# Three turns of a transformer kernel: split into fp16 halves first, then turned, in place of turned in f32 and then split

### What does this kernel compute?

```python
# x: 3125 x 256 f32; four mixing layers, then an edge sum and experts
for i in range(4):
    h = layernorm(x, ln1_g[i], ln1_b[i])                   # z1
    q = softmax(split(h @ Wq) * scale, axis=-1)            # q, 8 heads of 32
    k = softmax(split(h @ Wk) * scale, axis=-2)
    v = split(h @ Wv)
    context = einsum('bhnd,bhne->bhde', k, v)
    x = x + (q @ context) @ Wo + bo
    h = layernorm(x, ln2_g[i], ln2_b[i])                   # z2
    x = x + gelu(h @ W1[i] + b1[i]) @ W2[i] + b2[i]        # 256 -> 1024 -> 256
```

### What does the change do?

Each token-major tile is split first: ScalarE copies the f32 tile to fp16 (high), VectorE writes the rest (low), both into a token-major buffer TB of 5 x 512 fp16. TensorE then turns the four 125 x 128 blocks of a tile by fp16 products into one PSUM bank, and ScalarE evicts all four in one copy of 128 x 500. ZN2 becomes a view of TB, and z2 is written to ZN. In the streams, ScalarE's high copy stands two units ahead of the turn and VectorE's low part one unit ahead; a turn now waits for the low half of its own tile, where it waited for the f32 tile and for the low half of the tile two before. A few semaphores are merged.

```diff
+            def turn(j):                                   # TensorE
+                for k in range(2 * KD):
+                    ins = pe.transpose(turned(j)[:, k, :], TB[:, j, k * 128:(k + 1) * 128], IDH[0:P, 0:P])
+                return ins
             def z1_t(g, n0, j):
                 n = n0 + j
-                pe.wait_ge(z1_done, T + n + 1)
+                pe.wait_ge(t1_lo, n + 1)
                 if j >= 2:
-                    pe.wait_ge(t1_lo, n - 1)
-                for h in range(KD):
-                    ins = pe.transpose(PT[j % 2][:, h * P:(h + 1) * P], ZN[:, j, h * 128:(h + 1) * 128], ID[0:P, 0:P])
-                ins.then_inc(t1_mm, 1)
+                    pe.wait_ge(t1_out, n - 1)
+                turn(j).then_inc(t1_mm, 1)
...
-            def z1_hi(g, n0, j):                           # ScalarE; q and z2 alike
-                act.wait_ge(t1_mm, n0 + j + 1)
-                act.activation(Z1H[:, :, ds((g * TG + j) * P, P)], halves(PT[j % 2][:, 0:2 * P]),
-                               ACT.Copy).then_inc(t1_hi, 1)
+            def z1_hi(n0, j):
+                act.wait_ge(z1_done, T + n0 + j + 1)
+                act.activation(TB[:, j, 0:D], ZN[:, j, :], ACT.Copy).then_inc(t1_hi, 1)
+            def z1_out(g, n0, j):
+                act.wait_ge(t1_mm, n0 + j + 1)
+                act.activation(Z1T[:, :, ds((g * TG + j) * P, P)], turned(j), ACT.Copy).then_inc(t1_out, 1)
...
+                    if not first and not final and u + 2 in T1_AT:          # ScalarE, ahead of unit u
+                        z1_hi(T + (it - 1) * TG, u + 2 - T1_AT[0])
                     if not first and not final and u in T1_AT:
-                        z1_hi(g - 1, T + (it - 1) * TG, u - T1_AT[0])
+                        z1_out(g - 1, T + (it - 1) * TG, u - T1_AT[0])
+                    if not last and u + 2 in TQ_AT:
+                        q_hi(it + 1, u + 2 - TQ_AT[0])
                     if not last and u in TQ_AT:
-                        q_hi(it + 1, u - TQ_AT[0])
+                        q_out(it + 1, u - TQ_AT[0])
                     unit(it, u)
                 unit(it, 2 * NF)
                 for j in range(TG * (not last)):
                     z2_hi(it + 1, j)
+                for j in range(TG * (not last)):
+                    z2_out(it + 1, j)
...
-            def z1_low(g, n0, j):                          # VectorE; q and z2 alike
+            def z1_low(n0, j):
                 dve.wait_ge(t1_hi, n0 + j + 1)
-                cols = ds((g * TG + j) * P, P)
-                dve.tensor_tensor(Z1L[:, :, cols], halves(PT[j % 2][:, 0:2 * P]), Z1H[:, :, cols],
-                                  ALU.subtract).then_inc(t1_lo, 1)
+                dve.wait_ge(z1_done, T + n0 + j + 1)
+                dve.tensor_tensor(TB[:, j, D:2 * D], ZN[:, j, :], TB[:, j, 0:D], ALU.subtract).then_inc(t1_lo, 1)
...
-                    if not first and not final and u in T1_AT:              # VectorE, ahead of unit u - 1
-                        z1_low(g - 1, T + (it - 1) * TG, u - T1_AT[0])
-                    if not last and u in TQ_AT:
-                        q_low(it + 1, u - TQ_AT[0])
+                    if not first and not final and u + 1 in T1_AT:
+                        z1_low(T + (it - 1) * TG, u + 1 - T1_AT[0])
+                    if not last and u + 1 in TQ_AT:
+                        q_low(it + 1, u + 1 - TQ_AT[0])
...
+    Z2_LOW = ((0, 1, 2), (3, 4), (), (), ())
                 for j in range(TG):                        # VectorE, the products with W2
                     x2(g, it, j)
-                    if j == TG - 1 and not last:
-                        z2_low(it + 1, j)
+                    if not last:
+                        for i in Z2_LOW[j]:
+                            z2_low(it + 1, i)
...
-                    if j < TG - 1 and not last:
-                        for i in T2_AT[j]:
-                            z2_low(it + 1, i)
...
                 for j in range(TG):                        # VectorE, start of a layer
                     q_norm(l * G, j)
-                for j in range(TG):
-                    q_low(l * G, j)
+                    if j >= 1:
+                        q_low(l * G, j - 1)
+                q_low(l * G, TG - 1)
```

More of the change, by code:

```diff
@@ L101, in build @@
         Z1H = ZB[:, 0:KD * N].rearrange("p (k n) -> p k n", k=KD)
+        Z1T = ZB[:, 0:2 * KD * N].rearrange("p (k n) -> p k n", k=2 * KD)
         Z1L = ZB[:, KD * N:2 * KD * N].rearrange("p (k n) -> p k n", k=KD)
@@ L129, in build @@
         ZN = sb("ZN", [P, TG, D], f32)
-        ZN2 = sb("ZN2", [P, TG, D], f32)
+        TB = sb("TB", [P, TG, 2 * D], f16)
+        ZN2 = TB[:, :, :].bitcast(f32)
         Z2B = sb("Z2B", [128, 2 * KD * NG], f16)
         Z2H = Z2B[:, 0:KD * NG].rearrange("p (k n) -> p k n", k=KD)
+        Z2T = Z2B[:, :].rearrange("p (k n) -> p k n", k=2 * KD)
         Z2L = Z2B[:, KD * NG:2 * KD * NG].rearrange("p (k n) -> p k n", k=KD)
@@ L182, in build @@
         QTH = QTB[:, 0:KD * NG].rearrange("p (k n) -> p k n", k=KD)
+        QTT = QTB[:, :].rearrange("p (k n) -> p k n", k=2 * KD)
         QTL = QTB[:, KD * NG:2 * KD * NG].rearrange("p (k n) -> p k n", k=KD)
@@ L293, in build @@
         bo_mm = sem("bo_mm")
-        bv_done = sem("bv_done")
         rows_done = sem("rows_done")
@@ L298, in build @@
         t1_mm = sem("t1_mm")
+        t1_out = sem("t1_out")
         t1_hi = sem("t1_hi")
@@ L376, in build @@
         pw_done = sem("pw_done")
-        yz_done = sem("yz_done")
-        tok_done = sem("tok_done")
         e_flags = sem("e_flags")
@@ L396, in build @@
         tq_mm = sem("tq_mm")
+        tq_out = sem("tq_out")
         tq_hi = sem("tq_hi")
@@ L402, in build @@
         t2_mm = sem("t2_mm")
+        t2_out = sem("t2_out")
         t2_hi = sem("t2_hi")
@@ L438, in halves, with turned @@
             return b.rearrange("p (k c) -> p k c", k=KD)
+        def turned(j):
+            return PT[j % 2][:, :].bitcast(f16)[:, 0:512].rearrange("p (k c) -> p k c", k=2 * KD)[:, :, 0:P]
         x_t = A["x"].rearrange("(t p) d -> p t d", p=P)
@@ L573, in _ @@
                                     pattern=[[1, P]], channel_multiplier=-1))
+            made = n[0]
             pool.memset(OH[:, :, :], 0.0).then_inc(const_done, 1)
@@ L634, in _ @@
             pool.iota(ROW[:, :, RW - 2:RW].bitcast(f32), [[P, T], [0, 1]], base=-N, channel_multiplier=1,
-                      allow_small_or_imprecise_dtypes=True).then_inc(tok_done, 1)
-            pool.wait_ge(tok_done, 1)
+                      allow_small_or_imprecise_dtypes=True).then_inc(pool_chain, 1)
+            pool.wait_ge(pool_chain, made + 1)
             pool.wait_ge(route_done, 1)
@@ L729, in q_hi, with q_out, z2_out @@
             def q_hi(it, j):
+                act.wait_ge(qn_done, it * TG + j + 1)
+                act.activation(TB[:, j, 0:D], QS[:, j, :], ACT.Copy, scale=QS_).then_inc(tq_hi, 1)
+            def q_out(it, j):
                 act.wait_ge(tq_mm, it * TG + j + 1)
-                act.activation(QTH[:, :, j * P:(j + 1) * P], halves(PT[j % 2][:, 0:2 * P]), ACT.Copy,
-                               scale=QS_).then_inc(tq_hi, 1)
+                act.activation(QTT[:, :, j * P:(j + 1) * P], turned(j), ACT.Copy).then_inc(tq_out, 1)
             def z2_hi(it, j):
+                act.wait_ge(z2_done, it * TG + j + 1)
+                act.activation(TB[:, j, 0:D], ZN[:, j, :], ACT.Copy).then_inc(t2_hi, 1)
+            def z2_out(it, j):
                 act.wait_ge(t2_mm, it * TG + j + 1)
-                act.activation(Z2H[:, :, j * P:(j + 1) * P], halves(PT[j % 2][:, 0:2 * P]),
-                               ACT.Copy).then_inc(t2_hi, 1)
+                act.activation(Z2T[:, :, j * P:(j + 1) * P], turned(j), ACT.Copy).then_inc(t2_out, 1)
             def unit(it, u):
@@ L796, in _ @@
             for g in range(G):
+                for j in range(TG):
+                    z1_hi(g * TG, j)
                 for c in range(HQ):
@@ L800, in _ @@
                     for j in Z1_AT[c]:
-                        z1_hi(g, g * TG, j)
+                        z1_out(g, g * TG, j)
             head(0)
@@ L826, in layer @@
                 q_exp(l * G)
-                for j in range(TG):
-                    q_hi(l * G, j)
+                for j in range(TG + 1):
+                    if j < TG:
+                        q_hi(l * G, j)
+                    if j >= 1:
+                        q_out(l * G, j - 1)
                 for j in range(TG):
                     z2_hi(l * G, j)
+                for j in range(TG):
+                    z2_out(l * G, j)
                 q_exp(l * G + 1)
@@ L837, in layer @@
                 for j in range(TG * (not final)):
-                    z1_hi(G - 1, T + (l * G + G - 1) * TG, j)
+                    z1_hi(T + (l * G + G - 1) * TG, j)
+                for j in range(TG * (not final)):
+                    z1_out(G - 1, T + (l * G + G - 1) * TG, j)
             with act.Fori(0, L - 1) as l:
```

(57 more changed lines are left out.)

### What did one profiled run look like?

How to read it: one execution, slowest core, us unless ns; L and a number is a source line. 1 busy time by engine, 2 the same in 40 slices (tenths; PEclk the granted TensorE clock), 3 DMA queues, 4 the chain that set the end, 5 groups by cost and what they waited for, 6 DMA issues and landing times.

```text
span 1814.5 us, 36066 instructions
## 1 busy us (share of the span) xinstructions
PE 1478.3 (81%) x11875; PEld 1197.3 (66%) x11875; DVE 1243.7 (69%) x3713; ACT 770.4 (42%) x1702; POOL 685.8 (38%) x821
## 2 busy tenths in 40 slices
PE   4876789899787989989799899788999847249996
PEld 4654667788565878766677778457888737237774
DVE  7458778786567878757678785668777465426775
ACT  6554345553233434434144453324454302236663
POOL 2001434445200444440034445003555330447887
PEclk9999899999897999989799999889999975569998
DMA  5002412112110222221011112101222513154541
GB/s 127 1 24 81 146 47 57 54 55 64 54 49 4 59 57 58 59 82 48 2 45 56 53 56 71 38 1 38 63 61 68 87 29 119 36 153 138 150 110 27
DMA packets 70819, 114.62 MB, mean 63 GB/s; under 512 B 20290, under 2 KB 50822, under 8 KB 70648
## 3 DMA queue, kind: packets, MB, share of 16 engines
q0 software_dynamic: 33936, 68.55, 13.9%
q1 hardware_dynamic: 36712, 43.97, 8.3%
HBM read 97.25 MB, written 17.78 MB: 63 GB/s over the span
## 4 chain that ended last, share of the span: by engine, by line
PE 53%; DVE 18%; issue 9%; ACT 6%; POOL 2%; DVEq 1%; DMA 1%; SPq 0%; POOLq 0%; ACTq 0%
PE PA L1574 24%; PE PH L1574 15%; PE PC L1821 3%; ACT HFB L750 2%; DVE HLB L1527 2%; PE PC L1673 1%; POOL dispatched L641 1%; DVE ZN L951 1%; PE PT L1710 1%; PE PC L1803 1%; DVE HLB L1126 1%; PE PA L1953 1%; PE PT L1644 1%; ACT HHB L747 1%; PE PT L1731 1%
## 5 line engine op out<-in xcount | busy, mean ns | idle before, releaser
L611 POOL DMA_INDIRECT GB<-node_table,IB x400 | 392.1, 980 | 91.2 <-issue 73.3
L1574 PE MATMUL PH<-Z2B,W1H 128*128 128x250 f16 (+2 forms) x1536 | 348.0, 315 | 31.7 <-DVE Z2B L1117 17.9
L609 POOL TENSOR_TENSOR PPAD<-PPAD 128x1 f32<-128x1 f32 x200 | 48.0, 240 | 678.1 <-PE PC L1821 667.8
L1574 PE MATMUL PA<-W2H,HHB 128*125 128x256 f16 (+1 forms) x928 | 253.4, 273 | 1.0
L1574 PE MATMUL PA<-W2H,HLB 128*125 128x256 f16 (+1 forms) x928 | 252.9, 273 | 0.0
L1574 PE MATMUL PA<-W2L,HHB 128*125 128x256 f16 (+1 forms) x928 | 252.9, 273 | 0.0
L1574 PE MATMUL PH<-Z2B,W1L 128*128 128x375 f16 (+2 forms) x768 | 241.0, 314 | 0.0
L1574 PEld LDWEIGHTS PH<-Z2B,W1H 128*128 128x128 f16 x1536 | 141.5, 99 | 120.4 <-ACT HFB L750 33.2
L747 ACT ACTIVATE HHB<-PH,B1C 128x375 f16<-128x375 f32 (+1 forms) x320 | 168.0, 525 | 76.2 <-PE PH L1574 75.0
L736 ACT ACTIVATE Z2B<-PT 128x250 f16<-128x250 f32 x100 | 34.5, 379 | 375.9 <-PE PT L1731 375.6
L1126 DVE TENSOR_TENSOR HLB<-HFB,HHB 128x375 f16<-128x375 f32 (+1 forms) x320 | 151.6, 482 | 27.0 <-ACT HFB L750 26.5
(11 more groups left out here) (307 smaller groups left out, 3505.9 us busy)
## 6 DMA issues: line engine op xcount, KB each, us to landing
AB<-in_L_ffn_w SPq DMA_DIRECT2D x8, 1024.0 KB, 9.8
ZB<-in_L_ffn_w SPq DMA_DIRECT2D x8, 1024.0 KB, 8.7
GB<-node_table,IB POOLq DMA_INDIRECT x400, 2.8
SW<-in_L_mix_W SPq DMA_DIRECT2D x4, 1024.0 KB, 7.9
HHB<-in_L_mix_W SPq DMA_DIRECT2D x4, 1024.0 KB, 6.1
dispatched<-OH POOLq DMA_DIRECT2D x16, 249.9 KB, 5.9
QTB<-dispatched SPq DMA_DIRECT2D x8, 451.5 KB
X<-in_x SPq DMA_DIRECT2D x5, 560.0 KB
```

The costliest lines, as they stand in the source:

```text
L609: pool.tensor_tensor(PPAD[:, 2 + q:3 + q], PPAD[:, 0:1], PPAD[:, 1:2], ALU.add)
L611: pool.indirect_dma_start(out=GB[:, s, i, :], out_offset=None, in_=TAB, in_offset=bass.IndirectOffsetOnAxis(ap=IB[:, 2 * q + i:2 * q + i + ...
L1574: ins = pe.matmul(o, st(a, c), mv(b, c), start=(start and n == 0), stop=(stop and n == 3 * k - 1), **kw)
```

### How fast was the old version?

| | before |
|---|---|
| median of 3 executions | 1816.25 us |
| the profiled execution, its time | 1816.26 us |
| its span | 1814.5 us |
| PE busy | 1478.3 us (81%) |
| DVE busy | 1243.7 us (69%) |
| ACT busy | 770.4 us (42%) |
| chain that ended last, by engine | PE 53%, DVE 18%, issue 9%, ACT 6% |

### Did it help?

Run time went up by 4.3%.

The changed kernel takes 1892.03 us (median of 4, 1889.49 to 1893.5) against 1812.93 us for the kernel before, measured beside it: a ratio of 1.0434, 95% interval 1.0403 to 1.0466, slower by 79 us. The prediction was 1836 us with a range of 1812 to 1864.

A forecast was written before the change was run, and what follows sets the result against it. The prediction took TensorE as nearly full in a body, interrupted by waits on VectorE. Costs of 30 us (z1 turns) and 6 us (ScalarE), less gains of 10 and 6 us, gave +20 us: 1836 us, range 1812 to 1864.

The forecast's parts named there:

- the sum's main term: Units of the twelve bodies with a z1 turn: first turn waits for its low half, 2.5 us each, 30 us cost.
- TensorE gains nothing from four fp16 products in place of two f32 ones: Turns on TensorE: two f32 products hold it 0.22 us, four fp16 ones estimated the same, so almost no gain.
- ScalarE gets about 0.5 us more on each of ten tiles: Beside a body's units: high copy plus double-size eviction bring ScalarE to TensorE's load or over; about 6 us cost.
- Gains of 10 us at the edge of bodies and 6 us at the start of layers: Next body no longer waits for z2's low half, 0.5 us x 20; q's low halves go between norms, 1.5 us x 4.
- The strongest way to the other side: In the bodies: late z1 turn only moves waiting TensorE would meet later, both gains hold; about 1802 us, chance of faster 0.13.

### Why was the prediction wrong: the mechanism was named, its price and its reach were not?

The forecast was 1836 us, slower by 20; measured was 1892 us, slower by 79. The main cause is the order in which the three streams meet in the new scheme, not the added work: with the same instructions and five places in the streams moved, the kernel took 1824.4 us against the changed kernel's 1892.0. (Moved were z1's turns, two units later, the high copies with them, q's turns, one unit later, the low halves of z2, behind the reductions of q, and one block of squares in the opening, ahead of the high copies.)

The step that failed is the sum's main term, 30 us for a later z1 turn in twelve bodies: those bodies' units lost 42.1 us, and only about 19 of these are idle time of TensorE. The other 23 are its own work at a lower granted clock, which the forecast left out. Two stages that it put at nothing, the opening and the products with W2, lost 16.5 and 11.1 us more, and the units of the other bodies 12.6. The gains were 9 us where 16 were forecast. These pieces are from the spans of the two traces, which differ by 75 us.

- **TensorE gains nothing from four fp16 products in place of two f32 ones (forecast: 0.22 us either way).** Right. In the changed kernel a turn of four fp16 blocks that began at 783.01 let the next product start at 783.23, as the f32 pair had from 726.48 to 726.70.
- **The first z1 turn comes about 2.5 us later, and twelve bodies pay 2.5 us each, 30 us.** The delay was right (from 0.46 to 2.98 us behind the f32 tile). The price was the step that failed: the units of those twelve bodies lost 42.1 us (265.7 to 307.8). The forecast took a wait for its own length. TensorE was busy there for 249.0 us where it had been for 225.8; with the five places moved it did the same products as in the changed kernel in 223.0 us, at a clock of 1.00. The clock had been below 1.00 in three of the twelve bodies and was so in all of them after the change, at 0.86 to 0.94. Behind the longer wait, 3.63 us in one body, the granted clock fell from 1.00 to 0.54 for about six microseconds, and TensorE ran mostly at 1.2 GHz. With VectorE's one-hot alone moved out from in front of the low half, TensorE waited 3.7 us in that body in three pieces of at most 2.6 us, the clock stayed at 1.00 and the units took 23.7 us in place of 26.1; the kernel took 1872.7 us. With z1's turns two units later it took 1866.0. The Trainium skill, in "TensorE: Matmul & The Clock Gate", Part 1, lists two rates for this clock, 1.2 GHz for an idle or cold engine and 2.4 GHz for a busy one. The traces agree, with 0.54 behind the wait over a stretch that is nearly all at the lower rate, and 1.00 in undisturbed units. The wait need not show in the total where the clock had fallen already: the third body of a layer had a 5.0 us wait before (3.4 us of it VectorE's own, for nothing that the profile shows), ran its units in 26.7 us, and after the change takes 26.2.
- **ScalarE gets about 0.5 us more on each of ten tiles, 6 us in all.** Too low. Its busy time grew by 145 us. In the last layer, where only q is turned beside the units, these went from 17.0 to 18.9 us a body; extra ScalarE copies alone, in the kernel before, brought 18.6 us, and 33 us over the kernel. The forecast saw ScalarE at TensorE's load beside the units and charged little for the tie. In that body ScalarE was then busy for 17.75 of 18.9 us, and the two waited for each other in turn (0.8 and 1.1 us in four pieces each). Order decides a part of this cost as well: with the five places moved, ScalarE's work was the same and the body took 18.2 us. By the Trainium skill, "VectorE: DVE Perf Modes", the section on the TRN2 errata, a ScalarE operation out of PSUM takes 172 cycles plus one per element of a row, at 1.2 GHz; worked out for 500 elements that is an estimate of 560 ns. The trace of the changed kernel has means of 586 to 621 ns for the three evictions.
- **ScalarE's high copy in front of the units.** Not seen. It stands two units ahead of the turn and waits for z1, and the Gelu of unit 1 waits behind it. With z1's turns two units later and the copy left in its place, TensorE waited 2.5 us for that Gelu in the body looked at, and the kernel took 1869.1 us. No run prices this apart from the late low half.
- **The opening.** Left out of the sum, and it lost 16.5 us. Five high copies that wait for z1 stood in front of ScalarE's squares for the histogram. With one block of squares put ahead, 9 us came back (the kernel took 1878.8 us). The other 7 are open; TensorE's waits for the turns of z1 there are 16.3 us where they were 7.1. The lower clock of this stage (0.73) is not what cost it: with z1's turns later it was 1.00 and the stage took 254.9 us (253.7 after the change), and with the extra ScalarE copies in the kernel before it was 0.73 and the stage took 237.8 (237.2 before).
- **The stage of the products with W2.** Left out too, and it lost 11.1 us: the low halves of z2 stood ahead of q's reductions. With them behind the reductions, among the five places moved, the stage took 358.4 us (357.9 before).
- **Gains of 10 us at the edge of bodies and 6 us at the start of layers.** Smaller: 6.7 us at the edges (26.9 to 20.2, and 20.2 to 20.3 in every run with the new scheme), and 2.4 us at the layers (320.7 to 318.3). The second is not clear of scatter, since runs in which that stretch was not altered had 318.3 to 322.2. The wait at a body's first unit now ends with one ScalarE eviction (6.5 us in 15 waits, against 17.9 in 19 for a copy and a subtraction).
- **The strongest way to the other side, that later waiting absorbs the z1 delay.** It did not; TensorE was the full engine in the units (18.6 of 21.0 us busy before, in one body), so a delay at unit 3 stayed to the end of the body.

The parts don't add. Moving z1's turns gave back 26 us, the opening 13, the one-hot 19, but with z1's wait gone the clock fell at q's instead (2.2 us, clock 0.93 over the body, in nine of the twelve). What is left with the five places moved is 14 us over the kernel before (10 us by the spans of the two traces): the opening holds 6.1, the other bodies' units 7.5 and the attention products 7.4, against 6.6 won in the z1 bodies and 6.7 at the edges. For the attention products the trace of that kernel shows ScalarE at the root: VectorE's sum that TensorE waits for (13.0 us, against 3.0 before) stands behind the last Gelus. That ScalarE's work is behind the units' part is likely from the copies, but was not tested in that kernel.

### What carries over to other kernels?

When an operand is to be prepared before TensorE takes it, rather than after, follow each engine's stream backwards from the new wait and list what stands in front of it; then look the other way, at what now stands behind the new instruction where it waits. Price a new TensorE wait by the trace's own waits of that length, with the granted clock behind them, and not by its length alone: here one wait of 3.6 us cost 2.4 us more than the same waiting in three pieces. The kernel before already had such a wait, 5.0 us long, with a clock of 0.87 over its body. And let the sum have a term for every stage in which a moved instruction stands: the two stages without one lost 27.6 us here. Four cheap products in place of two dear ones are worth nothing if the pace shows that both take 0.22 us.

### What did the runs show of the hardware?

- Two f32 transposes of 125 columns occupy TensorE for 0.22 us at clock 1.00, as long as four fp16 ones, though each one's duration differs (a mean of 283 ns for the turns of z1 in one body, and a median of 218 ns).
- Waits of the same length were not always followed by the same clock. Behind longest waits of 2.5 us (z1's turns later, the copies in place) and 2.6 us (the one-hot later) two bodies kept 1.00. Behind one of 2.2 us (z1's turns and copies later) and one of 2.7 us (the one-hot later) others stood at 0.93, and behind 3.1 to 5.0 us those looked at stood at 0.93 to 0.86. No run here says what else decides it.
- In the opening TensorE's busy time and the length of the stage were the same at a granted clock of 1.00 and of 0.73 (66.8 and 66.3 us busy in the same 84 us, before and with the extra copies), while in the units the lower clock cost 2.4 us in one body. Why the products of the opening don't feel it is open.
- The idle time of VectorE at the third body of a layer before the change (3.44 us, released by nothing in the profile) is 0.23 us after it at the same place. A small change of code moved it; why is open.
- A ScalarE copy of 128x500 fp16 from SBUF, behind other work, had a mean of 666 ns, against 586 ns from PSUM at the evictions of z2, in front of which ScalarE had idled.
